# A graph-attention layer with a routed feed-forward layer: the last node tile routed in steps 0 to 3 of its round, its padding issued by ScalarE's queue, expert tiles one step earlier

**Profile.** How to read it: one execution, slowest core, us unless ns; L and a number is a source line. 1 busy time by engine, 2 the same in 40 slices (tenths; PEclk the granted TensorE clock), 3 DMA queues, 4 the chain that set the end, 5 groups by cost and what they waited for, 6 DMA issues and landing times. The chain is left out here.

```text
span 2127.2 us, 52763 instructions
## 1 busy us (share of the span) xinstructions
PE 1883.1 (89%) x13147; PEld 1497.8 (70%) x13147; DVE 1302.1 (61%) x5059; ACT 1136.5 (53%) x2408; POOL 1098.9 (52%) x1132
## 2 busy tenths in 40 slices
PE   6559989999899998999898735999999999999898
PEld 4436656666666665666666424999999999999897
DVE  5347768777777777777777575556555555433122
ACT  3336656566666666666665543555545455543232
POOL 1277777777777777777777111333332333332122
PEclk9869999999999999999999856999999999999999
DMA  5454444444444444444444256998988989888785
GB/s 165 132 118 116 110 114 113 113 115 112 111 114 111 114 114 110 115 114 110 113 114 108 73 183 161 210 209 209 209 192 200 209 199 212 204 195 189 171 179 110
DMA packets 347603, 312.21 MB, mean 147 GB/s; under 512 B 237001, under 2 KB 289929, under 8 KB 347197
## 3 DMA queue, kind: packets, MB, share of 16 engines
q1 hardware_dynamic: 280689, 164.69, 35.2%
q0 software_dynamic: 60144, 138.34, 25.6%
q10 hardware_dynamic: 6620, 7.48, 1.1%
HBM read 270.66 MB, written 41.67 MB: 147 GB/s over the span
## 5 line engine op out<-in xcount | busy, mean ns | idle before, releaser
L563 POOL DMA_INDIRECT region<-table,idx x832 | 811.8, 976 | 273.7 <-issue 223.3
L627 ACT COPY region<-psA 128x384 f32 x832 | 567.0, 682 | 373.7 <-DVE tmp L761 313.5
L825 PE MATMUL psA<-region 128*128 128x129 f32 x3328 | 609.6, 308 | 2.5 <-DVE region L751 2.1
L825 PEld LDWEIGHTS psA<-region 128*128 128x128 f32 x3328 | 462.7, 201 | 70.8 <-issue 31.0
L1076 POOL DMA_INDIRECT out<-ys,node x105 | 166.3, 1584 | 547.4 <-DVE ys L1495 503.9
L1609 PE MATMUL psH_x<-xsT,region 128*128 128x128 f32 x3360 | 400.5, 278 | 19.1 <-DMA region<-in_ffn_W 19.1
L1609 PEld LDWEIGHTS psH_x<-xsT,region 128*128 128x128 f32 x3360 | 391.0, 194 | 25.3 <-DMA region<-in_ffn_W 16.4
L1243 ACT ACTIVATE region<-psH_x,b1T 128x128 f32<-128x128 f32 x840 | 236.5, 372 | 288.8 <-PE psH_x L1609 288.3
L1622 PE MATMUL psY<-region 128*128 x1680 | 379.8, 379 | 0.0
L1622 PEld LDWEIGHTS psY<-region 128*128 128x128 f32 x1680 | 311.5, 190 | 37.7
L825 PE MATMUL psA<-region,Eb 128*8 128x129 f32 x1664 | 334.0, 284 | 0.0
(11 more groups left out here) (215 smaller groups left out, 1633.8 us busy)
## 6 DMA issues: line engine op xcount, KB each, us to landing
region<-in_ffn_W SPq DMA_DIRECT2D x420, 256.0 KB
xs<-slot_rows SPq DMA_DIRECT2D x420, 32.0 KB
sdw<-sdst SPq DMA_DIRECT2D x832, 6.0 KB
region<-table,idx POOLq DMA_INDIRECT x832
region<-in_ffn_W SPq DMA_DIRECT2D x8, 1024.0 KB, 9.8
xr<-in_x SPq DMA_DIRECT2D x12, 512.0 KB, 5.5
out<-xr SPq DMA_DIRECT2D x12, 512.0 KB, 5.5
table<-row SPq DMA_DIRECT2D x5, 924.0 KB
```

The source lines that it names most:

```text
L563: nc.gpsimd.indirect_dma_start(G[:, b, t, :], None, table, bass.IndirectOffsetOnAxis(idx[:, b, t:t + 1], 0)).then_inc(gathered[b], 16)
L627: nc.scalar.copy(acc[:, :, bass.ds(values[0][t % QT], P)], columns(t)[:, :, 0:P]).then_inc(acc_copied, 1)
L825: last = nc.tensor.matmul(out, lhs, S[:, b, t, :], start=True, stop=True)
```

**Timings so far.**

| | before |
|---|---|
| time, median of 3 runs | 2126.81 us (2125.89 to 2136.0) |
| the profiled execution's own time | 2128.96 us |
| its span in the profile | 2127.2 us |
| granted TensorE clock, mean | 0.936 |
| TensorE (PE) busy over the span | 1883.1 us, 89% |
| PE busy, 1350 to 1850 us of the span | 100% of each 100 us stretch, DMA share 0.88 to 0.91 |
| PE busy, 1290 to 1350 us | 42.77 of 60 us |
| PE busy, 1950 to 2000 us | 41.34 of 50 us, granted clock 0.93 |

**Reference program.**

```python
# x: (6250, 256); src, dst: 106250 edges sorted by dst; 8 experts, top 2
x = x + gnn(layernorm(x), [src, dst], W, a_src, a_dst, gamma, beta)

# second half: y = layernorm(x)
gate_logits = y @ Wg + bg                       # (6250, 8)
top_w, top_i = jax.lax.top_k(gate_logits, 2)
top_w = jax.nn.softmax(top_w, axis=-1)
w_dense = jnp.sum(one_hot(top_i, E) * top_w[..., None], axis=1)
out = zeros
for e in range(8):
    h = gelu(y @ W1[e] + b1[e])                 # 256 -> 1024
    out = out + w_dense[:, e:e + 1] * (h @ W2[e] + b2[e])   # 1024 -> 256
x = x + out
```

**Patch.**

`LATE` goes from 4 to 3, so expert tile i stands in step `i = 8 (r - 3) + s - 3` of round r: each tile comes one step earlier relative to all routing work. In the last round (r = 13), which has only the single-tile group 12 to route, flip, logits, choice, ranks, places, scatter and the last table move from steps 1 to 7 into steps 0 to 3. The eight padding DMAs go from SyncE's queue, where they stood in the loading of tile 88's rows, to ScalarE's queue, four each in steps 4 and 5 of that round; SyncE still waits for all eight at tile 88.

```diff
-STEPS, LEAD, LATE = 8, 3, 4
+STEPS, LEAD, LATE = 8, 3, 3
...
@@ GpSimd
-                if r is not None and r >= 1:
+                if r == G:
+                    if s == 1:
+                        number_nodes(G - 1)
+                    if s == 2:
+                        scatter(G - 1, 0, 8)
+                elif r is not None and r >= 1:
                     if s == 3:
                         number_nodes(r - 1)
...
@@ SyncE, load_rows
                     if f == PHASES:
-                        pad_slots(sp, mybir.EngineType.SP, range(0, E))
                         sp.wait_ge(padded, 16 * E)
...
@@ ScalarE
                 if s == 0 and r >= 1:
                     norm2(r - 1)
+                if r == G:
+                    if s == 0:
+                        turned(len(PAIRS) - 1)
+                    if s == 2:
+                        weigh(G - 1)
+                    if s in (4, 5):
+                        act.wait_ge(table_made, PHASES + 1)
+                        pad_slots(act, mybir.EngineType.Activation, range((s - 4) * (E // 2), (s - 3) * (E // 2)))
+                    continue
...
@@ VectorE
+                if r == G:
+                    if s == 1:
+                        choose(G - 1)
+                    if s == 2:
+                        settle_slots(G - 1)
+                    if s == 3:
+                        list_tiles(G - 1)
+                    continue
...
@@ TensorE
+                if r == G:
+                    if s == 0:
+                        flip(len(PAIRS) - 1)
+                    if s == 1:
+                        logit(G - 1, len(PAIRS) - 1)
+                    if s == 2:
+                        ranks(G - 1)
+                    continue
```

**Predicted.** It took TensorE as busy without a gap from 1350 us, fed by SyncE's in-order queue. Ten phases adding 64 to 88 us, less 9.75 at the padding, gave 2181 to 2205; it took 2194 us, range 2166 to 2214.

**Effect.** Run time went up by 3.2%.

| | before | after |
|---|---|---|
| time, median of 6 runs | 2126.81 us | 2195.16 us (2188.04 to 2204.16) |
| ratio of after to before, 95% interval | | 1.0316 [1.029, 1.0343] |
| span of the profiled execution | 2127.2 us | 2187.7 us |
| first `up` to the end of the span | 815.6 us | 874.3 us |
| ahead of the first `up` | 1311.6 us | 1313.4 us |

The kernel became 3.16% slower. The page after has a new large item; here are its groups for `up` (now L1630), with busy time and mean behind the first bar and the idle time before it behind the second. Before, the matmuls' group had 400.5 us of 278 ns each and 19.1 us idle.

The account below looks back on a forecast made before the run.

Parts of the forecast that it names:

- What limited the time: SyncE's queue issues rows, W1 and side in order; a wait at a phase's first rows also holds the next W1.
- Hold of the queue: Rows of tile 8f, one step closer to the scatters, hold SyncE's queue about 8.5 us, in ten phases.
- Idle time of TensorE: At each of ten phases TensorE waits for the held W1, 1488.2 against 1481.78 us: 6.4 us idle.
- Clock: If the clock falls after a phase's stop, TensorE loses 2.4 us more, in each of ten phases.
- The padding: At tile 88 the 7.35 us W1 stop and slow pass (6.13 instead of 3.73) go: 9.75 us back, once.
- The earlier start: First expert tile waits for its own scatters and W1, which no step number moves; returns about nothing.
- The sum: Ten phases cost 64 to 88 us, less 9.75: 54 to 78 us slower, 2181 to 2205, taken as 2194.
- Where TensorE was the limit: From 1350 us on TensorE is busy without a gap, each W1 load landing shortly before its tile.
- The other side: Held W1 loads land in time because queues have drained; only the padding's 9.75 us show: 2117 us.

**Why the prediction was right.**

The main cause of the measured 68 us: with the tiles one step earlier, the load of a phase's first rows comes up in SyncE's queue before the scatters that it must wait for have landed. The queue is held 6.9 us instead of 1.3 in each of the eight rounds up to 1900 us, and the W1 load behind it in program order goes out late. TensorE then stands still before `up`, the first matmuls of an expert tile, ten times for 3.55 to 6.77 us, 49.5 us in all, and its next passes are 18.5 us longer. With the shift by one step alone, on the otherwise unchanged kernel, the time was 3.47% above the kernel before. The whole change with the shift taken back was 0.17% under it. With the shift kept and only W1 issued ahead of the rows, the part of the program from the first expert tile on fell from 874.3 to 815.7 us.

Point by point:

- **What limited the time: the order of SyncE's queue, not TensorE's work.** The prediction said that a wait at the rows also holds the next W1. It does: after the scatters' landing at 1431.67 us the rows were issued at 1432.47, W1 from 1435.06, and `up` began at 1441.73, 0.05 us behind W1's landing. Where the wait takes place is stated by the Trainium skill, "DMA: Bandwidth & Descriptors", section "Anatomy of one DMA — SWDGE (gpsimd) path": DMA engines do not wait on semaphores; the wait happens on the issuing sequencer before dispatch. The traces agree: with the two loads swapped, the queue still waited 73.0 us in all for scatters, against 78.5, but TensorE's waits for W1 fell from 51.6 to 11.5 us.
- **Hold of the queue: 8.5 us predicted, 6.9 measured** (mean of the eight rounds; 6.6 in the round from 1420 us on). The sign of the whole case could be read before: in its trace this wait was there already, 1.3 us a round, which says that the scatters landed just behind the place where the load stood. One step (7 us) earlier, there was nothing left to absorb the difference.
- **Idle time of TensorE: 6.4 us a phase predicted, 4.95 measured** (49.5 over ten). The scatters landed about 0.9 us sooner after the `up` of their round than in the kernel before (rows at +11.3 instead of +12.2 us), and from the rows to `up` it took 9.26 us, not the 9.97 that the stop at the padding had shown. These two make up 1.6 of the 1.8 us by which the prediction was too high in this round, which had 4.60 us of idle time.
- **Clock: up to 2.4 us a phase predicted, 1.85 measured.** The ten passes behind a stop took 5.26 to 6.69 us, 18.5 us more in all than ten of 3.73. In 1350 to 1450 us, which holds two stops, the granted clock averaged 0.95 where it had been 1.00, and from 1441.7 to 1447.1 us, behind one stop of 4.60 us, it averaged 0.69, between its levels of 1.2 and 2.4 GHz. The Trainium skill, "TensorE: Matmul & The Clock Gate", section "HAM oscillation — how this bites in real kernels", describes a kernel whose waits for DMA throttle TensorE again at every tile; the rows here agree, once a phase.
- **The padding: 9.75 us back predicted, 9 to 11 measured.** Before, eight writes of blank rows in SyncE's queue held it once near the end. The stop of 7.35 us and its slow pass are gone. In two traces each, the part of the program from the first expert tile on took 804.5 and 806.4 us with the shift taken back, 815.6 and 815.2 us before: 9 to 11 us. Of the whole time only 3.6 us showed in the medians (2127.27 against 2130.85): the term is borne out in its stage, not in the total.
- **The earlier start: nothing predicted, nothing measured.** The first `up` started at 1313.37 us after and 1311.59 before; in both it stood behind a wait for its own W1, 7.63 and 5.96 us of idle time.
- **The sum.** 49.5 + 18.5 − 9.75 = 58.2 us; the traces differ by 58.7 us from the first `up` on and by 60.5 us in span. The prediction took 67 us. Its idle term was 64 us and so 14.5 too large. It says that 67 holds most of the clock loss, but what is left for that term, 67 + 9.75 − 64, is 12.8 us, about half of the 24 it had priced and 5.7 us less than the measured 18.5. With the clock loss in full its sum was 78 us. So two errors of opposite sign partly cancelled. That it hit the median, 2195.16 us against 2194, is luck to that degree, and for another reason too: the traced execution took 2189.67 us, 5.5 us less than the median, and no trace shows where the median one spends them.
- **Where TensorE was the limit.** The prediction had it busy without a gap from 1350 us on. That holds to 1900 us; behind it the kernel before also waited 1.50, 1.31 and 0.27 us for W1, beside the stop at the padding.
- **The other side.** The prediction's way to 2117 us was that the queues drain during the hold, so that the held W1 still lands in time. That holds in part: the transfer took 5.13 us from its last issue, where two in the kernel before had taken 7.55 and 7.87 us. That is 2.4 to 2.7 us won against 6.9 us of hold.

Two rivals fell. One was that the new last round or ScalarE's padding costs time: with both in place and the shift taken back, the kernel is not slower. The other was that W1 is late because its transfer meets more traffic: with only the order of the two loads swapped, most of the waits for W1 went, and in the kernel after the DMA share fell from 0.90 to 0.80 in 1350 to 1450 us, while the held transfers took 5.0 to 5.5 us where two in the kernel before had taken 7.55 and 7.87.

Traffic does matter to the scatters whose landing sets the hold. When a group's scatters were put into two steps instead of three, so that in one round the last was issued 4.9 us sooner, the time fell only to 2170.6 us, for the rows could be issued only 6.2 to 8.0 us behind it instead of 3.6 to 5.0. A W1 load had been issued 1.1 to 3.2 us ahead of it, instead of 6.4 to 7.8. With the scatters in their old steps and only the W1 load issued sooner, 1.0 to 2.8 us ahead of the last scatter, the rows followed it by 7.2 to 8.0 us too.

What stays open: in the edge stage, which the change doesn't touch, the last matmul started at 1211.2 us in both traces of the kernel before (not by about 1190, as the description of the kernel has it), and at 1213.3 to 1222.6 us in six traces of five changed kernels. Two traces of one of these differed by 4.8 us, but came from two chips. The kernel before had medians of 2126.81 and 2130.85 us in two sets of runs, and no trace of the slower set was kept. So whether the chip, the execution or the kernel moves this stage wasn't settled. In the traces it is where part of the gain went: with the shift taken back, the stage from the first `up` on was 11.1 and 8.8 us shorter than before, the whole span 2.0 and 6.1 us. That the 3.6 us between the medians have the same reason is likely, not shown.

**What to carry to other kernels.**

When a schedule is shifted, look first for waits that the trace already shows as short but never zero: a wait of 1.3 us a round means that the producer lands just behind its consumer, and a shift by a 7 us step turned it into 6.9 us. In a queue that issues in order, such a wait isn't paid by the load that needs it but by whatever stands behind it, so either put the urgent load (here W1) ahead of the one that may have to wait, or leave the full step between producer and consumer. The first left a loss of 0.49% here, the second none. Moving the producer forward instead brought only about 27 of the 68 us, since its last scatter then came right behind a W1 load and took longer to land. To price a stop, take one of the same kind from the trace of before, from the held issue to the start of the waiting pass, and count the slow pass behind it as well.

**What the runs showed of the hardware that was not expected.**

- Issuing the last scatter of a round 4.9 us earlier (measured from the same `up`), with four in a step, made it land only 2.3 us earlier: 6.53 us from issue to landing instead of 3.98. The landing goes with how long before the scatter a W1 load of 1 MB was issued. Where it was 6.4 to 7.8 us, the rows that wait for the landing were issued 3.6 to 5.0 us behind the scatter (20 rounds in two kernels); where it was 1.0 to 3.2 us, 6.2 to 8.0 us behind it (20 rounds in two others). In one of these others the scatters stood in their old steps and only the W1 load had moved.
- The length of a stop doesn't alone decide how slow the pass behind it is: 2.92 us of idle time were followed by a pass of 3.84 us at a granted clock of 1.00 in the kernel with W1 first, 2.81 us by one of 5.47 us at 0.69 in the kernel with the sooner scatters. One of 1.19 us, again with W1 first, was followed by 5.47 us at 0.69, so a short stop can cost more clock than a longer one.
